# Feed-forward weight pieces that begin in the second values' space, and end two steps sooner

### What does this kernel compute?

```python
def reference(x, ctx_1024, mask, g_xattn, g_ffn, Wq, bq, Wk, bk, Wv, bv, m1, m2, mb, w1, w2, b2):
    x = x + tanh(g_xattn[0]) * attention(layernorm(x), ctx_1024, ctx_1024, mask, Wq, bq, Wk, bk, Wv, bv)
    x = x + tanh(g_ffn[0]) * ffn(layernorm(x), m1, m2, mb, w1, w2, b2)
    return x

# attention: 16 heads of 32; scores - 10000 * (1 - mask), softmax, times the values
# ffn: in each of 32 blocks a controller picks one of 64 columns (argmax), and only that column's product counts
    quant_mask = argmax(einsum('bl,lxy->bxy', xf @ m1, m2) + mb, axis=-1)
    w = w1p[j, quant_mask];  v = w2p[j, quant_mask]          # w1p (32, 64, 512), w2p (32, 64, 512)
    res = einsum('ai,aij->aj', relu(einsum('ai,aji->aj', xf, w)), v) + b2
```

### Which lines change?

The pieces begin at step 13 and end at step 36: the steps are 13, 14, 16, 17, 19, 20, 22, 23, 25, 27, 28, 30, 31, 33, 34 and 36. Pieces 0 and 1 are loaded into the space of V1's values, right after GpSimd's split of the weights v, ahead of its split of c1; the other 14 take the four places of before in turn. GpSimd's split of c2 and the loads into c2's places come behind the splits of pieces 0 and 1, and its split of c3 behind seven pieces (five before). ScalarE's copy of the first values of V1 waits until pieces 0 and 1 are split.

```diff
-    _first = number("K", 1, 1)
-    SPILL_STEPS = [_first + (len(STEPS) - _first) * i // SPILLS for i in range(SPILLS)]
+
+    EARLY_PIECES, SPARE_STEPS = 2, 2
+    _first = number("V", 0, 1)
+    SPILL_STEPS = [_first + (len(STEPS) - SPARE_STEPS - _first) * i // SPILLS for i in range(SPILLS)]
+    C2_PIECE = sum(n < number("V", 0, ST - 1) for n in SPILL_STEPS)
+    assert C2_PIECE == EARLY_PIECES
     C3_PIECE = sum(n < number("V", 1, ST - 1) for n in SPILL_STEPS)
...
     def spill_place(n):
+        if n < EARLY_PIECES:
+            return V[:, ST + n * HALF:ST + (n + 1) * HALF, :]
+        n -= EARLY_PIECES
         return part(source(("c1", "c2")[n % SPILL_RING // 2]), n % 2)
...
-            if n + SPILL_RING < SPILLS:
+            if n >= EARLY_PIECES and n + SPILL_RING < SPILLS:
                 spill_load(n + SPILL_RING)
...
         split_lo_of("q")
         split_lo_of("v")
-
-        for i, name in enumerate(("c1", "c2")):
-            split_lo_of(name)
-            pool.wait_ge(split_lo[name], 2)
-            spill_load(2 * i)
-            spill_load(2 * i + 1)
+        for n in range(EARLY_PIECES):
+            spill_load(n)
+
         for n in range(SPILLS):
+            for at, name in enumerate(("c1", "c2")):
+                if n == at * C2_PIECE:
+                    split_lo_of(name)
+                    pool.wait_ge(split_lo[name], 2)
+                    spill_load(EARLY_PIECES + 2 * at)
+                    spill_load(EARLY_PIECES + 2 * at + 1)
             if n == C3_PIECE:
                 split_lo_of("c3")
             spill_split(n)
...
             if kind == "V":
+                if c == 1 and at == 0:
+                    act.wait_ge(spill_lo, EARLY_PIECES)
```

### What does the profiler show before the change?

One profiled execution on the slowest core, in us unless ns is written; L12 is line 12 of the kernel. 1 busy time (PEld: TensorE's weight loads), 2 busy tenths in 40 slices (PEclk: granted clock), 3 DMA queues, 4 the chain that ended last, 5 costly groups with the idle time before them and its releaser, 6 DMA issues.

```text
span 404.1 us, 8402 instructions; the slowest of 8 cores (401.5 to 404.1 us)
## 1 busy us (share of the span) xinstructions
PE 381.0 (94%) x3327; PEld 160.0 (40%) x3327; DVE 326.3 (81%) x637; ACT 222.3 (55%) x388; POOL 276.0 (68%) x139
## 2 busy tenths in 40 slices
PE   0999999999989999999999999999899998999996
PEld 0454433343333334344333333343274444445443
DVE  2856999999979999999899999657568999695541
ACT  4365343754427777787777877999921323221210
POOL 1083386999956999999989999999922564342530
PEclk9999999999999999999999999999999999999999
DMA  7789999989994830230006000460001141323130
GB/s 212 247 242 232 281 182 326 311 270 310 337 337 140 236 106 2 83 129 2 2 2 210 2 2 2 105 208 5 28 0 23 31 80 26 78 54 78 28 78 26
DMA packets 41271, 51.06 MB, mean 126 GB/s; under 512 B 20096, under 2 KB 29968, under 8 KB 40976
## 3 DMA queue, kind: packets, MB, share of 16 engines
q1 hardware_dynamic: 36592, 33.74, 31.2%
q0 software_dynamic: 4608, 16.78, 13.1%
q10 hardware_dynamic: 32, 0.00, 0.0%
HBM read 29.11 MB, written 9.44 MB: 95 GB/s over the span
## 4 chain that ended last, share of the span: by engine, by line
PE 54%; DVE 18%; POOL 7%; DMA 7%; ACT 6%; SPq 5%; issue 3%; ACTq 0%; DVEq 0%; POOLq 0%
PE banks L1028 15%; PE banks L1086 9%; PE banks L145 7%; PE banks L147 7%; PE banks L146 7%; SPq L334 5%; DVE maxima L964 3%; ACT arena L928 3%; DVE banks L535 3%; DMA arena<-in_w 3%; PE banks L644 2%; POOL arena L877 2%; DVE arena L1445 2%; DMA K_stack<-V 2%; PE banks L1092 2%
## 5 line engine op out<-in xcount | busy, mean ns | idle before, releaser
L928 ACT ACTIVATE arena<-banks 128x512 f32<-128x512 f32 x256 | 135.0, 611 | 29.0 <-PE banks L1028 28.2
L1028 PE MATMUL banks<-Q_stack,K_stack 98*32 98x512 f16 x1024 | 101.5, 381 | 0.7 <-ACT arena L928 0.3
L964 DVE TENSOR_REDUCE maxima<-banks 128x1 f32<-128x512 f32 x144 | 92.7, 686 | 7.0 <-PE banks L1028 7.0
L535 DVE CUSTOM_DVE_ANT_0 banks<-banks,arena 128x512 f32<-128x512 f32 x112 | 73.8, 725 | 5.6 <-PE banks L693 5.4
L1086 PE MATMUL banks<-arena,V 128*32 128x512 f32 x512 | 72.0, 594 | 0.7 <-ACT arena L910 0.7
L1028 PE MATMUL banks<-K_stack,Q_stack 97*32 97x512 f16 x576 | 65.5, 383 | 1.5 <-DVE maxima L964 0.7
L1252 POOL TENSOR_TENSOR arena<-arena 128x512 f16<-128x512 f32 x15 | 27.8, 1855 | 55.2 <-ACT arena L1309 41.9
L982 DVE TENSOR_TENSOR banks<-banks,arena 128x512 f32<-128x512 f32 (+1 forms) x59 | 48.3, 819 | 11.6 <-ACT arena L928 11.4
L877 POOL TENSOR_TENSOR arena<-arena 128x1536 f32<-128x1536 f32 (+1 forms) x16 | 51.2, 3198 | 6.7 <-ACT arena L928 6.6
L1028 PEld LDWEIGHTS banks<-Q_stack,K_stack 98*32 98x32 f16 x1024 | 32.3, 95 | 56.3 <-ACT arena L928 40.2
L882 POOL TENSOR_TENSOR arena<-arena 128x1536 f32<-128x1536 f32 (+1 forms) x16 | 51.1, 3193 | 2.3
(11 more groups left out here) (143 smaller groups left out, 536.7 us busy)
## 6 DMA issues: line engine op xcount, KB each, us to landing
arena<-in_w POOLq DMA_DIRECT2D x16, 512.0 KB, 11.2
w_spilled<-arena POOLq DMA_DIRECT2D x16, 512.0 KB, 8.8
K_stack<-w_spilled SPq DMA_DIRECT2D x6, 1024.0 KB, 8.4
arena<-in_ctxT SPq DMA_DIRECT2D x8, 512.0 KB, 9.0
K_stack<-arena SPq DMA_DIRECT2D x32, 128.0 KB, 7.2
K_stack<-V SPq DMA_DIRECT2D x16, 128.0 KB, 7.2
arena<-w_spilled SPq DMA_DIRECT2D x2, 1024.0 KB, 13.3
arena<-in_WkT SPq DMA_DIRECT2D x2, 512.0 KB, 5.6
```

The source lines that it names most:

```text
L535: dve.tensor_tensor_reduce(out=bank, in0=bank, in1=mask_b[:, c * N:(c + 1) * N], scale=1.0, scalar=LOWEST, op0=ALU.add, op1=ALU.max, accum ...
L928: act.activation(probs[u % 2, jj][:, h, :], banks[:, score_bank(SCORES * u + q), :], ACT.Exp).then_inc(exp_done, 1)
L964: dve.tensor_reduce(maxima[:, g, column:column + 1], bank, AX_X, ALU.max).then_inc(slot_free, 1)
L1028: last = pe.matmul(bank[at:at + W], left(slice(at, at + W)), right, start=True, stop=True)
```

### How long did it take before?

| what | value |
|---|---|
| time, median of 3 runs | 408.54 us (406.74 to 410.56) |
| profiled execution: time; span of the slowest core | 406.03 us; 404.1 us |
| spans of the 8 cores | 401.5 to 404.1 us |
| busy: TensorE, VectorE, GpSimd, ScalarE | 94%, 81%, 68%, 55% of the span |
| granted TensorE clock, all cores | 0.999 to 1.0 |
| load of one weight piece, issue to landing | 512 KB, median 11.2 us |
| store of one piece | 512 KB, median 8.8 us |
| `project` ends, `attend` begins (first exponential) | at about 124 us |

### What was expected?

While the weights are split, TensorE was taken to set the pace. -1.3 us at V3 and +1.0 us at piece 4 sum to -0.3 us: 408.2 us, 8 times in 10 between 405.0 and 412.0.

### What happened to the run time?

New time over old: 1.0126, so slower.

The kernel with the change takes 412.45 us (median, 411.71 to 414.20) against 408.06 us before (406.74 to 410.56): slower, by 4.39 us between the medians; the ratio that is estimated from all runs is 1.0126 with a 95% interval from 1.0086 to 1.0165. Its profiled execution took 411.71 us; the spans of its cores go from 403.8 to 409.9 us, where before they went from 401.5 to 404.1 us.

A forecast was written before the change was run, and what follows sets the result against it.

The forecast's parts named there:

- where TensorE idled: In the weight split, TensorE loses 0.54 us to V1's first values behind piece 2's load, 1.59 us to V3's behind K3's rows.
- V3 would be freed: At V3's first copy, GpSimd's last two loads fall two pieces sooner, K3's rows land earlier: -1.3 us of the 1.59 us.
- which transfer the early traffic delays: At step 19, two early loads and two stores (8 us of work) make piece 4's load 1 to 2 us later: +1.0 us.
- The way to the other side: At piece 4's load, half of the 8 us early traffic delays it, 1.3 us return at V3: 411.2 us; no own chance.
- +4 us and -1.3 us: Terms of the 411.2 us case: half of 8 us early traffic at piece 4's load, and 1.3 us back at V3.

### Why was the prediction wrong?

The prediction said no change: 408.2 us, from 405.0 to 412.0. Measured were 412.45 us against 408.06 us, a ratio of 1.0126 (1.0086 to 1.0165): slower.

**The main cause.** The change moves two reads of weights, 512 KB each, ahead to 31 us, into a stretch where the core's 16 DMA engines were already full (a mean share of 1.03 to 1.09 from 36 to 54 us before the change). The next part of the context, c2, is loaded just behind them. Its load took 20.06 us on the slowest core, and ScalarE split c2's halves at 52.71 and 56.81 us instead of 47.85 us. ScalarE copies the keys of part 1 (K1) out of the banks only behind that split, so TensorE stood still for 0.44 + 5.36 us. Adding the two reads alone to the kernel before took it to 412.24 us (ratio 1.0106, 1.0073 to 1.0139); taking them alone out of the change brought it back to 408.07 us (ratio to before 0.9989, 0.9961 to 1.0017), with the two early stores still in it. So it is shown from both sides that the early reads make the loss.

**Right: where TensorE idled, and that V3 would be freed.** The prediction read two losses of TensorE, 0.54 us at 60 to 66 us and 1.59 us at 114 to 120 us, and expected most of the second back, at the first copy of V3 (the values of the last part), because the last loads of weight pieces come sooner and the rows of K3 (the keys of that part), which that copy waits for, would land earlier. After the change TensorE is busy for 6.00 of 6 us at 114 to 120 us on the slowest core, and on seven cores of eight no copy of V3 waits for those rows; before, the first copy waited for them on five. That the earlier piece loads did it is not shown alone: with only the two reads added to the kernel before, whose pieces end late, the slowest core lost 0.17 us there as well, as V3 itself came later, while three other cores still waited for the rows.

**The step that failed: which transfer the early traffic delays.** The prediction counted the early traffic rightly as two loads and two stores, 2.1 MB or 8 us of DMA work, into a full stretch. It then followed it only into the load of piece 4, since that wait already stopped TensorE, and put +1.0 us there. It passed over c2, whose split had no wait in the rows of the slowest core before. Measured on the slowest core after the change: nothing at piece 4 (TensorE busy for 6.00 of 6 us from 60 to 66 and from 66 to 72 us), and 5.80 us at c2. The two reads, half of that traffic, were enough for a loss of this size: 412.24 us with them alone. GpSimd issues them, and the load of c2 that came late is issued by SyncE. The Trainium skill, "DMA: Bandwidth & Descriptors", "Issuing engines are not separate DMA queues", says that transfers started by ScalarE, SyncE or GpSimd run on the same 16 DMA engines and interleave; the trace agrees, since reads issued by GpSimd made a load issued by SyncE late. But having no wait is no measure of slack: on one core of before, core 2, ScalarE already waited 1.69 us for c2. The way to the other side that the prediction named, half of the early work showing up at piece 4 for 411.2 us, had the source, at another transfer. That its total came within 1.25 us of the measured time is partly luck: its terms were +4 us and -1.3 us, the measured ones stand in the sum below.

**The term that was missing: the clock.** After the change the granted clock of TensorE on the slowest core was 1.00 in all other stretches of `project`; in the stretch with the long stop it was 0.69 and in the next one 0.74. The matmuls behind the stop took 0.43 us, those from 63 us on 0.22 us, as the two levels of 1.2 and 2.4 GHz would have it. The same sequence of matmuls took 3.90 us behind the stop and 2.16 us ahead of it, so the clock cost 1.74 us on top of the stop. The Trainium skill, "TensorE: Matmul & The Clock Gate", "What's actually happening", lists these two levels, the lower one for an idle engine; the trace agrees with 0.43 and 0.22 us.

**The sum again.** The slowest core after is another one than before; at the third copy of V0, ahead of all this, it was 0.19 us later (44.53 against 44.34 us). +0.19 us, +5.80 us of stop, +1.74 us of clock, and -0.54 - 1.59 us for the two old waits, is +5.60 us; the first exponential came 5.78 us later (129.68 against 123.90 us), and from there to the end both kernels take 280.2 us. The remaining 0.2 us was not resolved. The medians differ by 4.39 us.

**Not the cause: c2 by itself, or the order on ScalarE alone.** With the load of c2 issued ahead of the early reads, c2 was in time on all cores, but then the high rows of K1 took 20.23 us to land, the first copy of K3 waited 6.48 us for them, and the kernel took 414.78 us. So the delay belongs to the early traffic; which transfer shows it is a matter of order. ScalarE splits c2 ahead of the copies of K1 in the kernel before too, so that order is not what lost the time; it only hands a late c2 on to TensorE. With the split put behind two of these copies the stop moved to piece 4 (a wait of 11.78 us) and the kernel took 416.55 us, but that edit by itself makes the load of piece 4 later, so it does not say what another order could save. What stays open is why even the change without its early reads was not faster than before, although its copies of V3 had no wait for the rows on seven cores of eight: its slowest core waited for the loads of pieces instead (4.95 us for one of them), and whether the two earlier stores do that was not tried.

### What carries over to other kernels?

Where the DMA engines are full, a transfer moved earlier is paid for by whatever stands behind it, so look at every transfer with a deadline in that stretch and not only at those that already stop something: a row without a wait tells nothing of how much time was left. Look at all cores for that, since the slowest one sets the time and one core may already show the wait. And before a load is put ahead to gain 1.6 us at the end of a stage, add the load by itself to the kernel: here two such loads cost 1.06%.

### What did the runs show of the hardware that was not expected?

In one execution the same transfer was late by very different amounts on the eight cores: after the change the wait for c2 was 0 us on core 3 and 7.61 us on core 4, with the same program. A stop of TensorE can cost more than its length: behind 5.80 us without work the granted clock was 0.74 over the next 6 us, and a sequence of matmuls that had taken 2.16 us took 3.90 us. The length of the stop alone did not decide it. In one execution of the kernel before with the two reads added, core 4 stopped for 3.49 us and went on at a granted clock of 1.00, its matmuls 0.22 us apart; core 0 stopped for 2.25 us, and behind the first matmul the next ones came 0.42 to 0.43 us apart, at a granted clock of 0.72 from 54 to 60 us (TensorE's timeline, core 4, then core 0):

```profile
56.39 0.39 PE L145 MATMUL banks<-arena 128*128 128x512 f16 x1 [3.49 <-DVE V L532]
56.61 0.38 PE L146 MATMUL banks<-arena 128*128 128x512 f16 x1
56.83 0.38 PE L147 MATMUL banks<-arena 128*128 128x512 f16 x1
```
```profile
56.10 0.43 PE L145 MATMUL banks<-arena 128*128 128x512 f16 x1 [2.25 <-DVE V L532]
56.33 0.63 PE L146 MATMUL banks<-arena 128*128 128x512 f16 x1
56.75 0.63 PE L147 MATMUL banks<-arena 128*128 128x512 f16 x1
```
